# Splitting the first chunk's embedding gathers into step 0's 32 rows and the other 96

### What does this kernel compute?

```python
e = jnp.stack([tbl_0[ids[:, 0]], ..., tbl_38[ids[:, 38]]], axis=1)     # 1024 x 39 x 16
x0 = xk = e
for idx, (W, b) in enumerate(params):                                  # three layers of 128
    z = jnp.einsum('bhd,bkd,hks->bsd', x0, xk, W) + b[None, :, None]
    z = jax.nn.relu(z)
    if idx != n_layers - 1:
        xk = z[:, :64, :]; direct.append(z[:, 64:, :])
    else:
        direct.append(z)
logit = jnp.sum(jnp.concatenate(direct, axis=1), axis=-1)              # 1024 x 256
h = jnp.concatenate([logit, dense_ctx], axis=1)
h = jnp.maximum(h @ W_top1 + b_top1, 0.0)
h = jnp.maximum(h @ W_top2 + b_top2, 0.0)
y = h @ W_top3
```

### What does the change do?

Chunk 0 is gathered by 39 gathers of 32 rows (step 0) followed by 39 of 96 rows, where 39 gathers of 128 rows stood. The 32 rows are stored and step 0's copies loaded from them; the other 96 rows are stored behind step 0's loads, and step 1's loads follow. The indices of the 96 rows are loaded once more, from partition 0 on, and the kernel's scratch for GpSimd's DMA descriptors is halved.

```diff
+FIRST_ROWS = ((0, SB), (SB, CHUNK))
...
+    ids_rest = sb("ids_rest", [CHUNK - SB, F], I32)
...
-    s_first = [sem(f"emb_gathered_first_{k}") for k in range(len(FIRST_BATCHES))]
+    s_first = [[sem(f"emb_gathered_{r}_{k}") for k in range(len(FIRST_BATCHES))] for r in ("first_step", "first")]
+    s_st0 = sem("x0_stored_first_step")
...
+            sp.dma_start(ids_rest[:, :], ids[SB:CHUNK, :]).then_inc(s_ids, 16)
...
-            def store(c, piece):
+            def store(c, piece, rows=(0, CHUNK), stored_in=s_st):
...
+                sp.dma_start(bass.AP(x0_dram.tensor, (at + f0) * PITCH + (c * CHUNK + b0) * D,
+                                     [[D, b1 - b0], [PITCH, f1 - f0], [1, D]]),
+                             e[b0:b1, f0:f1, :]).then_inc(stored_in, 16)
+
+            def store_first(r):
+                for k, count in enumerate(FIRST_BATCHES):
+                    sp.wait_ge(s_first[r][k], 16 * (count - (FIRST_BATCHES[k - 1] if k else 0)))
+                    for piece in FIRST_PIECES:
+                        if piece[1] == count or (k == 0 and piece[2]):
+                            store(0, piece, FIRST_ROWS[r], (s_st0, s_st)[r])
...
-            sp.wait_ge(s_st, stored(0))
+            store_first(0)
+            sp.wait_ge(s_st0, 16 * len(FIRST_PIECES))
             sp.wait_ge(s_xz, 1)
 
             load_shifts(0)
             for part in range(len(PARTS)):
                 load_middle(0, part)
                 load_outer(sp, 0, part)
+            store_first(1)
             sp.wait_ge(s_wp, 1)
+            sp.wait_ge(s_st, stored(0))
             load_shifts(1)
             load_shifts(2)
...
-            pool.wait_ge(s_ids, 16)
+            pool.wait_ge(s_ids, 32)
...
-            gather(2 * F)
+            for r, (b0, b1) in enumerate(FIRST_ROWS):
+                for f in range(F):
+                    landed = s_first[r][next(k for k, n in enumerate(FIRST_BATCHES) if f < n)]
+                    pool.indirect_dma_start(emb[b0:b1, 0, f * D:(f + 1) * D], None, tables[f][:, :],
+                                            bass.IndirectOffsetOnAxis(ap=ids_rest[:, f:f + 1] if b0 else ids_all[0:b1, 0, f:f + 1], axis=0)).then_inc(landed, 16)
+            done[0] = F
+            gather(F)
...
-    nc = bacc.Bacc("TRN2", target_bir_lowering=False, num_devices=1, dynamic_dma_scratch_size=8192)
+    nc = bacc.Bacc("TRN2", target_bir_lowering=False, num_devices=1, dynamic_dma_scratch_size=4096)
```

More of the change, by code:

```diff
@@ L262, in _ @@
                 sp.dma_start(stage[0:HALF, STAGE[l] + a + 1, :], flat[S * LAST:S * LAST + HALF, :]).then_inc(s_w, 16)
-            def store(c, piece):
+            def store(c, piece, rows=(0, CHUNK), stored_in=s_st):
                 f0, f1, at = piece
+                b0, b1 = rows
                 e = emb[:, c % 2, :].rearrange("b (f d) -> b f d", d=D)
-                sp.dma_start(bass.AP(x0_dram.tensor, (at + f0) * PITCH + c * CHUNK * D, [[D, CHUNK], [PITCH, f1 - f0], [1, D]]),
-                             e[:, f0:f1, :]).then_inc(s_st, 16)
+                sp.dma_start(bass.AP(x0_dram.tensor, (at + f0) * PITCH + (c * CHUNK + b0) * D,
[7 more added lines that the diff above has]
+                            store(0, piece, FIRST_ROWS[r], (s_st0, s_st)[r])
             def load_shifts(s):
@@ L348, in gather @@
                         pool.wait_ge(s_st, stored(c - 2))
-                    landed = s_emb[c % 2] if c else s_first[next(k for k, n in enumerate(FIRST_BATCHES) if f < n)]
+                    landed = s_emb[c % 2]
                     pool.indirect_dma_start(emb[:, c % 2, f * D:(f + 1) * D], None, tables[f][:, :],
```

### What did one profiled run look like?

The page is one execution under the profiler, slowest core; times in us unless marked ns, Lnnn a source line. Parts: engine busy times, 40 slices in busy tenths (PEclk is TensorE's granted clock), DMA queues, the critical chain, the costliest instruction groups (busy, mean ns, idle before and its releaser), DMA issues.

```text
span 1300.0 us, 11539 instructions
## 1 busy us (share of the span) xinstructions
PE 1185.8 (91%) x3832; PEld 725.8 (56%) x3832; DVE 1106.2 (85%) x747; ACT 544.2 (42%) x575; POOL 841.8 (65%) x502
## 2 busy tenths in 40 slices
PE   0046999999999999999999999999999999999978
PEld 0022556665566666556665566665666656666546
DVE  3044989999999999999998999999999999999972
ACT  0021544444444444444444444444444444444434
POOL 6775577787777777677887687777775555452210
PEclk9988999999999999999999999999999999999989
DMA  5399989899999999999899999999899999886110
GB/s 113 47 211 194 189 190 199 199 210 204 206 207 201 201 193 197 192 209 199 196 203 199 216 199 194 194 209 192 200 198 204 203 202 211 190 192 162 46 43 1
DMA packets 205632, 234.45 MB, mean 180 GB/s; under 512 B 84546, under 2 KB 96691, under 8 KB 205572
## 3 DMA queue, kind: packets, MB, share of 16 engines
q1 hardware_dynamic: 151844, 156.40, 57.6%
q10 hardware_dynamic: 43744, 74.74, 25.9%
q0 software_dynamic: 9984, 2.58, 2.0%
HBM read 229.83 MB, written 3.81 MB: 180 GB/s over the span
## 4 chain that ended last, share of the span: by engine, by line
PE 79%; SPq 7%; DVE 4%; POOL 3%; issue 3%; DMA 2%; ACT 0%; DVEq 0%; ACTq 0%
PE z_ps L444 30%; PE z_ps L396 13%; PE z_ps L420 8%; PE z_ps L408 7%; PE z_ps L409 7%; PE z_ps L436 4%; PE z_ps L429 4%; PE z_ps L428 4%; SPq L222 3%; POOL emb L350 3%; DVE s_low L717 2%; SPq L278 1%; SPq L268 1%; DVE prod_ps L692 1%; DVE prod L706 1%
## 5 line engine op out<-in xcount | busy, mean ns | idle before, releaser
L366 POOL TENSOR_TENSOR plow<-prod,p_high 128x1024 fp32r<-128x1024 f32 x128 | 305.1, 2389 | 320.5 <-ACT p_high L556 319.1
L444 PE MATMUL z_ps<-prod,w 128*128 128x512 f32 x1024 | 461.2, 593 | 0.0
L706 DVE TENSOR_TENSOR prod<-x_pair,x_dup 128x2048 f32<-128x2048 f32 x192 | 438.3, 2283 | 13.9 <-DMA x_pair<-x_scratch 12.1
L547 ACT CAST s_high<-prod_ps 128x1536 fp32r<-128x1536 f32 (+1 forms) x192 | 249.6, 1300 | 455.9 <-DVE prod_ps L692 287.2
L350 POOL DMA_INDIRECT emb<-tbl,ids_all x312 | 304.1, 975 | 80.9 <-issue 74.7
L692 DVE TENSOR_TENSOR prod_ps<-x_pair,x_dup 128x1536 f32<-128x1536 f32 (+1 forms) x192 | 304.2, 1584 | 31.8 <-ACT x_dup L570 13.4
L444 PEld LDWEIGHTS z_ps<-prod,w 128*128 128x128 f32 x1024 | 194.5, 190 | 194.6 <-issue 184.5
L717 DVE TENSOR_TENSOR s_low<-prod_ps,s_high 128x1536 fp32r<-128x1536 f32 (+1 forms) x192 | 268.2, 1397 | 38.0 <-ACT s_high L547 37.9
L396 PE MATMUL z_ps<-x_shift,w 117*128 117x512 f32 x434 | 200.3, 602 | 82.3 <-DVE x_shift L740 76.4
L359 POOL TENSOR_TENSOR x_shift<-x_shift,x_rep 117x2048 f32<-117x2048 f32 (+1 forms) x58 | 233.8, 4036 | 4.3 <-DMA x_rep<-x_scratch 3.8
L408 PE MATMUL z_ps<-s_high,w_hi 128*128 128x512 f32 x448 | 215.0, 480 | 13.2 <-ACT s_high L547 7.1
(11 more groups left out here) (70 smaller groups left out, 551.1 us busy)
## 6 DMA issues: line engine op xcount, KB each, us to landing
x_pair<-x_scratch SPq DMA_DIRECT2D x96, 512.0 KB, 10.2
x_pair<-x_scratch ACTq DMA_DIRECT2D x180, 256.0 KB, 9.0
x_shift<-x_scratch SPq DMA_DIRECT2D x93, 312.0 KB
x_pair<-x_scratch SPq DMA_DIRECT2D x64, 384.0 KB, 8.0
x_pair<-x_scratch ACTq DMA_DIRECT2D x120, 192.0 KB, 9.0
x_shift<-x_scratch SPq DMA_DIRECT2D x62, 234.0 KB
x_pair<-x_scratch SPq DMA_DIRECT2D x64, 128.0 KB, 8.9
x_rep<-x_scratch SPq DMA_DIRECT2D x93, 78.0 KB
```

What stands on the lines that cost most here:

```text
L366: nc.gpsimd.tensor_tensor(plow[:, at:at + 2, :], prod[:, at:at + 2, :], p_high[:, 2 * j:2 * j + 2, :].bitcast(FP32), ALU.subtract).then_in ...
L444: last = nc.tensor.matmul(z_ps[l][:, :], w_32[:, plain_at(l, t), :], prod[:, U_SLOT[k] + t - a, :], start=False, stop=False)
L547: nc.scalar.copy(s_high[:, g % 2, 0:b - a, :], prod_ps[:, 0:b - a, :]).then_inc(s_hs, 1)
L706: nc.vector.tensor_tensor(prod[:, at:at + b - a, :], x0_pair[:, s % 2, a:b, :], x_in(l, s)[:, :].unsqueeze(1).to_broadcast([S, b - a, N]), ...
```

### How fast was the old version?

| | before |
|---|---|
| time, median of 3 (lowest to highest) | 1303.45 us (1298.8 to 1307.38) |
| the profiled execution's own time / its span | 1301.88 us / 1300.0 us |
| TensorE busy | 1185.8 us (91%) |
| VectorE busy | 1106.2 us (85%) |
| GpSimd busy | 841.8 us (65%), of it 304.1 us in 312 gathers |
| ScalarE busy | 544.2 us (42%) |
| chain of waits, by engine | TensorE 79%, SyncE's queue 7%, VectorE 4%, GpSimd 3%, issue 3% |

### What happened to the run time?

Change in run time: +3.5%.

| | before | after |
|---|---|---|
| time, median (lowest to highest) | 1301.31 us (1298.8 to 1307.38), 4 runs | 1348.43 us (1347.37 to 1349.63), 4 runs |
| the profiled execution's own time / its span | 1301.88 / 1300.0 us | 1347.37 / 1345.6 us |
| first gather starts | 4.14 us | 4.79 us |
| chunk 1's first gather (the 40th before, the 79th after) starts | 55.41 us | 103.12 us |
| GpSimd's first subtraction starts (layer 1 of step 0) | 106.34 us | 161.24 us |

The change makes the kernel slower: the ratio is 1.0352, with a 95% interval of 1.0327 to 1.0376.

The account below looks back on a forecast made before the run. GpSimd's in-order queue was taken to bound the opening: +39 us for 39 added gathers, about 5 us off for load waits and traffic, a few possibly added, net about +35 us, giving 1338 us, between 1317 and 1357.

Parts of the forecast that it names:

- The path: Opening stretch: GpSimd's instruction order sets its end; TensorE, full from 200 us on, cannot make up a delay later.
- The size of the delay: GpSimd's first subtraction, layer 1 of step 0: 39 fixed parts later, +39 us, at least 12 and at most 49.
- The fixed part of a gather: GpSimd's 39 added gathers: most of 0.94 us taken as fixed, about 1.0 us each with the gap, +39 us.
- The halved scratch: GpSimd's descriptor scratch: together with TensorE's second slow start it may add a few us.
- second slow start of TensorE: TensorE after its longer idle time: together with the halved descriptor scratch it may add a few us.
- Step 0 sooner: Step 0's own rows in the opening: land perhaps 10 us earlier, gaining nothing since TensorE then waits longer for GpSimd.
- What was given back: Steps 1 to 3: load waits at step 3 can go and subtractions meet less traffic, about 5 us off.
- The rival: GpSimd's gathers cost nearly by rows, 32-row about 0.25 us; 12 us delay absorbed, about 1303 us; within 1% given 0.07.

### Why was the prediction right, and which of its terms were off?

**The cause.** The main cause of the slowdown, 1301.31 to 1348.43 us, is that splitting chunk 0 adds 39 gathers, and a gather of 32 rows costs GpSimd nearly as much time as one of 128. They stand in GpSimd's in-order queue ahead of the first subtraction that TensorE needs, which moved from 106.34 to 161.24 us; TensorE's wait for it grew from 5.03 to 62.50 us. Two runs show it from both sides. The kernel before with 39 useless 32-row gathers added ahead of that subtraction, and no other edit of the work, took 1343.4 us against 1300.25. The changed kernel with chunk 1's 39 gathers left out, so that the count was again 78, took 1313.01 us against 1299.07.

**The path.** The prediction said that GpSimd's instruction order sets the end of the opening, and that TensorE, full from 200 us on, cannot make up what is lost there. That held: after the change TensorE is busy for 198.00 us of the 198 from 247 to 445 us. The size of the delay did not: the prediction put the subtraction 39 us later and at most 49, and it came 54.90 us later.

**The fixed part of a gather, mis-sized.** The prediction took about 1.0 us for a gather's fixed part with its gap, 39 us in all. The medians are 0.867 us for 32 rows, 0.920 for 96 and 0.944 for 128, so a row costs (944 - 867) / 96 = 0.80 ns, and the fixed part is 0.84 us and the gap of 0.30: 1.14 us, or 44.5 us for 39. The Trainium skill, page "DMA: Bandwidth & Descriptors", section "Anatomy of one DMA — SWDGE (gpsimd) path", calls descriptor generation "small, variable" and says that many descriptors can be emitted before the increment shows; by these medians the trace agrees for the increment, 77 ns for 96 more rows. Chunk 0's gathers took 47.06 us more than before; the remaining 2.6 us are longer gathers beside VectorE's work (below).

**The halved scratch, a term left open.** The prediction allowed "a few" microseconds for the halved descriptor scratch and for a second slow start of TensorE (slower matmuls after its longer idle time) together. The scratch showed as one stop of 6.62 us ahead of the subtraction. Halving it alone in the kernel before brought such stops and made it 0.44% slower (1305.95 us against 1300.25). The second slow start added nothing: the first two matmuls on a late subtraction's result took 1.22 us and the eight behind the last such wait 4.75 us, before and after alike, since TensorE had already waited about 5 us twice there before.

**Step 0 sooner, mis-sized but harmless.** Step 0's rows were to land perhaps 10 us sooner. The 39 small gathers took 49.08 us where 39 full ones took 51.27, and TensorE's first matmul came at 73.56 us, against 76.40. As the prediction said, this gained nothing, since TensorE then waited longer for GpSimd.

**What was given back, mis-sized.** The prediction took off about 5 us for shorter load waits and lighter traffic. The subtraction came 54.90 us later and the end of the span 45.6 us later, so 9.3 us were made up. Of it 3.9 lie between the second subtractions and step 3's product, where the kernel before had waited 3.83 us for a load; the change has no such wait, since its loads were done by then. Another 2.55 us lie between step 0's first subtraction and step 1's pair: the kernel before had a gather of 2.83 us and a subtraction of 3.02 us there, against 0.95 and 2.35. The last 2.9 us are not traced further.

**The rival.** For no loss at all the prediction asked for gathers that cost nearly in proportion to their rows, with a 32-row gather at about 0.25 us. It took 0.87.

**Net.** Predicted +35 us and 1338 us, measured +47 and 1348.43, inside the range of 1317 to 1357. The 12 us between them are mostly the fixed part (44.5 - 39 = 5.5 us) and the stop of 6.62 us; the longer gathers of both chunks (about 3.4 us) and the larger recovery (9.3 - 5 = 4.3 us) nearly cancel. So the mechanism was right, and the total came nearer than the delay of the subtraction did (39 us against 54.90) only because the larger recovery offset part of that error, which is luck.

**The later loads.** That the 96 rows are stored late was not in the prediction. With the gather count put back to 78 the change was still 14 us slower, and there VectorE waited 18.28 and 8.48 us for the loads of steps 1 and 2. In the change itself this is hidden behind GpSimd. Putting the first subtractions ahead of chunk 1's gathers removed the long wait but left 1334.89 us: step 3's loads, which stand behind chunk 1's store on SyncE, then came late instead, and TensorE waited 22.68 us for them.

### What carries over to other kernels?

Before a gather is split to get its first rows sooner, look at how its cost divides between the instruction and its rows: here 32 rows cost 1.17 us with the gap and 128 rows 1.25, so a split in two nearly doubles the queue's time (98.33 us against 51.27 for chunk 0) and brings the first part hardly sooner. Then ask what stands behind the gathers in the same in-order queue, since that work pays for every added one. Putting that work ahead of the gathers helps little if the gathered rows are needed soon after: here a store of them stood ahead of step 3's loads.

### What did the runs show of the hardware?

- A smaller scratch for descriptors cost time here. At 8192, in the kernel before and in the change alike, GpSimd made no stop of over 0.5 us between gathers that has no other cause named; at 4096, in both, it stopped for 6.6 to 9.2 us about once per chunk. Where the stops fall goes by rows and not by gathers: in the kernel before the first came after 67 gathers of 128 rows, in the change after 39 of 32, 39 of 96 and 28 of 128, which are the same 8576 rows, and each later one after another 39 gathers of 128 rows. The stops are about as long as such a gather takes to land (median 7.4 us in the change). That GpSimd waits there for space in the scratch is argued from this, not shown. The Trainium skill, page "DMA: Bandwidth & Descriptors", section "SWDGE vs HWDGE vs iDMA", says that these descriptors are kept in rings in an SBUF carveout. No run here shows where they lie.
- Gathers last longer beside VectorE's products whose two operands both lie in SBUF: in the change one took 2.17 us and the next 1.36 while two such products ran from 119.68 to 123.64 us, against 0.94 otherwise, while gathers beside products with one operand in PSUM (86.56 to 88.84 us) kept 0.92. The Trainium skill, page "SBUF — State Buffer", section "Who interferes with whom", has two-input VectorE instructions contend with GpSimd instructions that read SBUF; these rows agree with that.
